# Cross-attention on one core: output weights loaded ahead of keys, a late output tile in another bank, and the order of the key matmuls

### What does this kernel compute?

```python
q = _heads(hidden_states @ to_q_w)
h_txt = _sdpa(q, _heads(ehs_txt @ to_k_w), _heads(ehs_txt @ to_v_w))   # softmax(q k / sqrt(32)) v
...
out = _merge(h_txt) + ...          # the other three branches have no keys
out = out @ to_out_w + to_out_b
out = (out + residual) / RESCALE   # RESCALE = 1.0
```

### Which lines change?

SyncE issues the loads of the output weights in unit 3, ahead of a load of keys, and no longer in unit 4 behind a value store and an input tile. ScalarE copies the second slice of them behind the queries and not ahead of them. Output tile `LATE - 2` goes to the queries' bank and `LATE - 1` to the output bank, where it was the other way round for `LATE - 1`. The first three tiles of the second half of the keys run their first slice right behind the first half's first slice (nine matmuls), and their second slice behind the first half's last.

```diff
--- before.py
+++ after.py
@@ -178,6 +178,10 @@
         V_IN = {0: (6,), 1: (7,), 2: (8,), 3: (9,)}
         WO_UNIT = 4
         WO_DVE = (1, 3)
+
+        def out_bank(j):
+
+            return QBANK if j == LATE - 2 else OBANK
 
         def unit(u):
             return 0 <= u < UNITS
@@ -308,15 +312,16 @@
                                 wait_v_stored(n)
                     load_values(b + 1, g)
                 if u == 4:
+                    for n in range(7, 10):
+                        wait_v_stored(n)
+                    for j in range(2):
+                        load_residual(j)
+                if u == WO_UNIT - 1:
 
                     sp.wait_ge(wo_copied, 16)
                     sp.wait_ge(v_ready, len(V_ORDER))
                     for k in range(G):
                         sp.dma_start(wo_s[:, LO, k, :].bitcast(F32), wo_rows[k]).then_inc(wo_in[k], 16)
-                    for n in range(7, 10):
-                        wait_v_stored(n)
-                    for j in range(2):
-                        load_residual(j)
                 if unit(u + 2 + G):
                     sp.wait_ge(s_ready, 2 * (u + 3))
                     load_keys(u + 2 + G)
@@ -473,10 +478,10 @@
                     exponentials(u + 2, 0)
                 if u == WO_UNIT:
                     wo_hi(0)
-                    wo_hi(1)
                 if unit(u + 3):
                     queries_hi(u + 3)
                 if u == WO_UNIT:
+                    wo_hi(1)
                     wo_hi(2)
                 if unit(u + 2):
                     exponentials(u + 2, 1)
@@ -568,11 +573,11 @@
                 if u == 6:
                     dve.wait_ge(bias_in, 16)
                 if u - 6 >= 0:
-                    output(u - 6, u - 6, OBANK)
+                    output(u - 6, u - 6, out_bank(u - 6))
                 if unit(u + 1):
                     transpose(u + 1, 0)
                 if u == UNITS - 1:
-                    output(LATE - 1, LATE - 1, QBANK)
+                    output(LATE - 1, LATE - 1, out_bank(LATE - 1))
                 if unit(u):
                     attention_lo(u)
                 if unit(u + 2):
@@ -596,25 +601,40 @@
 
         @block.tensor
         def _(pe):
-            def keys(group, ready=None):
-                for k in range(KC):
-                    hi_first = group == 0 and k == 0
-                    for tiles in (PASSES[:1], PASSES[1:]) if hi_first else (PASSES,):
-                        if hi_first and tiles[0] == (HI, HI):
-                            pe.wait_ge(hi_done, 2)
-                        elif group == 0:
-                            pe.wait_ge(lo_done, 2 * k + 2)
-                        for m in range(G):
-                            if k == 0 and group == 1 and m >= 3:
-                                pe.wait_ge(k_moved, m - 2)
-                            for a, c in tiles:
-                                last = nc.tensor.matmul(psum[:, k_banks[group][m], 0:HALF],
-                                                        wk_s[:, a, k, m * P:(m + 1) * P],
-                                                        ctx_s[:, c, k, group * HALF:(group + 1) * HALF],
-                                                        start=k == 0 and (a, c) == PASSES[0],
-                                                        stop=k == KC - 1 and (a, c) == PASSES[2])
-                            if k == KC - 1:
-                                last.then_inc(k_ready, 1)
+            def key_tile(group, k, m, tiles=PASSES):
+                for a, c in tiles:
+                    last = nc.tensor.matmul(psum[:, k_banks[group][m], 0:HALF], wk_s[:, a, k, m * P:(m + 1) * P],
+                                            ctx_s[:, c, k, group * HALF:(group + 1) * HALF],
+                                            start=k == 0 and (a, c) == PASSES[0],
+                                            stop=k == KC - 1 and (a, c) == PASSES[2])
+                if k == KC - 1:
+                    last.then_inc(k_ready, 1)
+
+            AHEAD = 3
+
+            def keys():
+                pe.wait_ge(hi_done, 2)
+                for m in range(G):
+                    key_tile(0, 0, m, PASSES[:1])
+                pe.wait_ge(lo_done, 2)
+                for m in range(G):
+                    key_tile(0, 0, m, PASSES[1:])
+                for m in range(AHEAD):
+                    key_tile(1, 0, m)
+                for k in range(1, KC):
+                    pe.wait_ge(lo_done, 2 * k + 2)
+                    for m in range(G):
+                        key_tile(0, k, m)
+                for m in range(AHEAD):
+                    key_tile(1, 1, m)
+                for k in range(2):
+                    for m in range(AHEAD, G):
+                        if k == 0:
+                            pe.wait_ge(k_moved, m - AHEAD + 1)
+                        key_tile(1, k, m)
+                for k in range(2, KC):
+                    for m in range(G):
+                        key_tile(1, k, m)
 
             def values(n):
                 h, r = V_ORDER[n]
@@ -692,7 +712,8 @@
                                                     pT[rows, :, 32 * j:32 * j + 32], start=i == 0, stop=i == 2)
                 done.then_inc(pv_ready, 1)
 
-            def output(j, bank):
+            def output(j):
+                bank = out_bank(j)
                 if j == 0:
                     pe.wait_ge(v_moved, len(V_ORDER))
                 if j % G == 0:
@@ -700,7 +721,7 @@
                 if bank == QBANK:
                     pe.wait_ge(ql_done, UNITS)
                 elif j >= 1:
-                    pe.wait_ge(out_done, j)
+                    pe.wait_ge(out_done, j - 1 if j == LATE - 1 else j)
                 project(bank, wo_s, j % G, a_s[j // G % 2], first_output=j == 0).then_inc(o_ready, 1)
 
             def last_output(n, k_tiles):
@@ -710,9 +731,9 @@
                     if bank in (SBANK, SBANK + 1):
                         pe.wait_ge(sub_done, 2 * UNITS)
                     elif bank == OBANK:
+                        pe.wait_ge(out_done, LATE)
+                    elif bank == QBANK:
                         pe.wait_ge(out_done, LATE - 1)
-                    elif bank == QBANK:
-                        pe.wait_ge(out_done, LATE)
                     else:
                         pe.wait_ge(al_done, UNITS)
                 done = project(bank, wo_s, m, a_s[(B - 1) % 2], k_tiles, cols)
@@ -722,8 +743,7 @@
             pe.wait_ge(warm_set, 1)
             for i in range(WAKE):
                 nc.tensor.matmul(psum[:, 7, 0:P], warm, warm, start=True, stop=True)
-            keys(0)
-            keys(1)
+            keys()
             pe.wait_ge(lo_done, KV_LOADS)
             values(0)
             values(1)
@@ -745,14 +765,14 @@
                 if unit(u + 3):
                     queries(u + 3)
                 if u - G >= 0 and not unit(u + 3) and unit(u + 2):
-                    output(u - G, OBANK)
+                    output(u - G)
                 if unit(u + 2):
                     scores(u + 2, 1)
                 for n in V_IN.get(u, ()):
                     values(n)
                 if u - G >= 0 and (unit(u + 3) or not unit(u + 2)):
-                    output(u - G, OBANK)
-            output(LATE - 1, QBANK)
+                    output(u - G)
+            output(LATE - 1)
             last_output(0, range(0, G - 1))
             last_output(1, range(0, G - 1))
             attend(UNITS - 1)
```

### What did one profiled run look like?

How to read it: one execution, slowest core, us unless ns; L and a number is a source line. 1 busy time by engine, 2 the same in 40 slices (tenths; PEclk the granted TensorE clock), 3 DMA queues, 4 the chain that set the end, 5 groups by cost and what they waited for, 6 DMA issues and landing times.

```text
span 496.0 us, 13788 instructions
## 1 busy us (share of the span) xinstructions
PE 482.7 (97%) x6033; PEld 410.7 (83%) x6033; DVE 373.3 (75%) x575; ACT 159.8 (32%) x263; POOL 163.5 (33%) x147
## 2 busy tenths in 40 slices
PE   7999999999599999999999999999999999999797
PEld 7999998888488888878888788888888888888686
DVE  5864355888687888878888888888888888878713
ACT  6854123343433233233233233333232232222100
POOL 2081013543643343334433343333433331212100
PEclk9999999999799999999999999999999999999999
DMA  8999212234523344332343244323342333111332
GB/s 292 352 305 361 70 47 80 67 84 120 190 86 92 91 111 125 93 92 92 106 127 92 75 123 124 96 77 104 112 124 77 92 102 90 45 44 56 95 130 106
DMA packets 46341, 58.84 MB, mean 119 GB/s; under 512 B 16458, under 2 KB 26666, under 8 KB 46250
## 3 DMA queue, kind: packets, MB, share of 16 engines
q1 hardware_dynamic: 46282, 57.97, 37.8%
HBM read 42.72 MB, written 16.86 MB: 120 GB/s over the span
## 4 chain that ended last, share of the span: by engine, by line
PE 87%; SPq 4%; DVE 4%; DMA 3%; ACT 1%; issue 1%; POOL 0%; DVEq 0%; ACTq 0%
PE psum L641 52%; PE psum L671 13%; PE psum L690 10%; PE psum L611 6%; PE psum L629 5%; SPq L252 2%; DMA work<-wk 1%; DMA arena<-wo_scratch 1%; SPq L233 1%; DVE work L518 1%; DVE arena L493 1%; DVE smax L516 1%; DVE ssum L524 1%; SPq L227 1%; ACT work L424 1%
## 5 line engine op out<-in xcount | busy, mean ns | idle before, releaser
L641 PE MATMUL psum<-arena 128*128 128x512 f32 (+1 forms) x1215 | 287.5, 389 | 2.8 <-DVE io L555 2.8
L641 PEld LDWEIGHTS psum<-arena 128*128 128x128 f32 x1215 | 223.5, 189 | 45.9 <-DVE io L555 3.0
L368 POOL TENSOR_TENSOR work<-work,ssum 128x616 f32<-128x616 f32 x80 | 97.6, 1220 | 241.8 <-DVE ssum L526 241.8
L424 ACT ACTIVATE work<-work 128x616 f32<-128x616 f32 x80 | 57.7, 721 | 173.5 <-DVE work L518 173.5
L524 DVE TENSOR_REDUCE ssum<-work 128x8 f32<-128x616 f32 x80 | 63.6, 795 | 36.3 <-ACT work L424 35.0
L671 PE MATMUL psum<-arena 128*128 128x308 f32 x480 | 85.7, 314 | 5.3 <-DVE work L518 5.2
L671 PEld LDWEIGHTS psum<-arena 128*128 128x128 f32 x480 | 72.9, 190 | 16.3 <-issue 12.9
L535 DVE STREAM_TRANSPOSE work<-work 128x640 f32<-128x640 f32 x80 | 67.0, 838 | 17.9 <-PE psum L690 17.9
L493 DVE TENSOR_TENSOR arena<-psum,arena 128x512 fp32r<-128x512 f32 (+1 forms) x90 | 57.8, 649 | 28.8 <-ACT arena L428 19.9
L516 DVE TENSOR_REDUCE smax<-psum 128x8 f32<-128x616 f32 x80 | 62.9, 787 | 8.4 <-PE psum L671 8.4
L518 DVE TENSOR_TENSOR work<-psum,smax 128x616 f32<-128x616 f32 x80 | 64.0, 800 | 2.7
(11 more groups left out here) (22 smaller groups left out, 110.1 us busy)
## 6 DMA issues: line engine op xcount, KB each, us to landing
xstage<-xT SPq DMA_DIRECT2D x37, 256.0 KB, 4.0
io<-xT SPq DMA_DIRECT2D x35, 256.0 KB, 4.0
outT<-io SPq DMA_DIRECT2D x35, 256.0 KB, 2.9
arena<-v_scratch SPq DMA_DIRECT2D x96, 40.0 KB
k_scratch<-arena SPq DMA_DIRECT2D x4, 770.0 KB, 6.8
arena<-k_scratch SPq DMA_DIRECT2D x140, 19.2 KB, 2.1
work<-wk SPq DMA_DIRECT2D x8, 320.0 KB, 4.8
work<-wv SPq DMA_DIRECT2D x8, 320.0 KB, 5.2
```

Source lines behind the costliest of these rows:

```text
L368: nc.gpsimd.tensor_tensor(p, p, rows8(ssum, i).unsqueeze(3).broadcast_to([P, TT, 2, KEYS]), ALU.mult).then_inc(norm_done, 1)
L424: nc.scalar.activation(p, p, ACT.Exp, scale=SCALE).then_inc(exp_done, 1)
L641: last = nc.tensor.matmul(psum[:, bank, cols], w[:, a, k, m * P:(m + 1) * P], moving[:, c, k, cols], start=(k == 0 and i == 0), stop=(k == ...
```

### How long did it take before?

| | |
|---|---|
| median of 3 runs | 499.52 us (499.29 to 500.72) |
| the profiled execution's own time | 497.77 us |
| its span in the profile | 496.0 us |
| TensorE matmul (PE) busy | 482.7 us, 97% of the span |
| VectorE (DVE) busy | 373.3 us, 75% |
| ScalarE (ACT) busy | 159.8 us, 32% |
| GpSimd (POOL) busy | 163.5 us, 33% |
| granted TensorE clock, mean of the span | 0.993 |

### What was predicted before the run?

TensorE, busy 97% of the span, was taken to bound the kernel, so its few waits count. Terms 1.3 + 3.2 + 1.8 - 0.3 + 2.7 = 8.7 us, from 499.5 to 490.8 us, range 489.2 to 493.4.

### What happened to the run time?

Run time went down by 1.8%.

The changed kernel takes 490.61 us, the median of 4 runs (490.36 to 490.88), against 499.55 us beside it (4 runs, 499.29 to 500.72). The ratio is 0.9822, 95% interval 0.9804 to 0.984: 8.9 us less. On a second occasion the two stood at 490.35 and 499.16 us, ratio 0.9823 (0.9792 to 0.9855). The kernel before varies more than this shows: sixteen executions on a third occasion had a median of 497.67 us (496.33 to 501.42). Over all 37 timed executions of it the median is 499.16 us, over eight of the changed kernel 490.56.

A forecast was written before the change was run, and what follows sets the result against it.

The forecast's parts named there:

- Nine key matmuls fill the first gap: At the keys, nine matmuls taking 1.29 us move into TensorE's 1.40 us idle gap before the next slice: 1.3 us gained.
- The early output weights cut the wait to about 1.8 us: At the output weights, loads issued at about 117.9 cut TensorE's 5.01 us wait to about 1.8 us, 3.2 less.
- The clock stays at full speed behind the shorter wait: Behind the output weights' wait, the clock stays at 1.00 instead of 0.69 for 6.1 us: about 1.8 us gained.
- The copies between score steps cost 0.3 us: At the output weights, the remaining copies, now between score steps, may cost 0.3 us.
- The late tile gives 2.7 us: Near the end, TensorE's 2.75 us wait for VectorE to empty the bank goes whole: 2.7 us gained.
- The rival: Output weights land late behind small value transfers and denser TensorE gets a lower clock elsewhere: 501 us; slower given 0.01.

### Why the total came out as forecast while two of its terms did not

The main cause of the measured 8.9 us (499.55 to 490.61) is that three waits of TensorE, which is busy for 97% of the span before and 99% after, are gone or shorter: 1.40, 5.01 and 2.75 us became 0.33, 1.84 and none. Executions of the kernel before also lost time to a lower granted clock behind the last of the three, 2.6 us in one of two profiles. With one part of the change undone at a time, the kernel lost 1.0 us (keys), 2.3 to 2.6 (output weights) and 4.2 to 4.5 (late tile), together 7.5 to 8.1 us. From two traces of each kernel (a unit is one step of the loop over 40 units, each with its attention as 32x32 matmuls):

| stretch of TensorE | before | changed | gain |
|---|---|---|---|
| span's start to the first values | 41.21, 41.12 us | 40.13, 39.93 us | 1.1 to 1.2 us |
| attention of unit 5 to that of unit 6 | 16.94, 15.81 | 13.66, 13.10 | 3.3 and 2.7 |
| attention of unit 38 to that of unit 39 | 16.72, 19.32 | 13.88, 13.89 | 2.8 and 5.4 |

The gains of each pair add up to 7.2 and 9.3 us, and the spans differ by 496.0 - 488.8 = 7.2 and 497.7 - 488.3 = 9.4 us, so hardly anything happened elsewhere. The forecast was 8.7 us: 1.3 for the keys, 3.2 + 1.8 - 0.3 for the output weights, 2.7 for the late tile.

- **Nine key matmuls fill the first gap: right, a little large.** The forecast was 1.3 us from filling the wait of 1.40 us for the split of the next slice. The first values start 1.1 to 1.2 us earlier. With the keys alone in the old order the kernel took 491.38 us against 490.35 beside it, 1.0 us; its executions reach from 490.87 to 491.86, those of the changed kernel from 490.02 to 490.89.
- **The early output weights cut the wait to about 1.8 us: right.** It is 1.84 us, from the chain that was forecast: ScalarE copies the queries at 122.63 and no longer at 127.22, of which about 1.1 us is the earlier end of the keys, and VectorE's subtractions and score steps follow. In the forecast the landing of the first slice, near 123, still set the first copy; in the trace it landed by about 119.9, and the copy at 121.87 stood behind ScalarE's own exponentials, which left the wait as forecast. That 3.2 us go was right for the first pair of profiles (5.01 us before). The wait before depends on when the transfer lands: 4.02 us in a second profile, 3.79 with the weights' load and the order of the copies alone put back, and that kernel took 492.94 us, 2.3 to 2.6 more than the changed one.
- **The clock stays at full speed behind the shorter wait, worth 1.8 us: this step failed.** In one profile of the changed kernel it was 0.50 for about 3.4 us behind the 1.84 us wait, and 15 matmuls took 5.19 us and not 3.60: 1.6 us lost, where the kernel before lost 1.7 behind the long wait (6 and 15 matmuls in 1.88 and 4.55 us, against 1.12 and 3.60). In another profile it stayed at 1.00 and they took 3.61. Even there only 0.56 us came of it (13.10 us for the stretch against 13.66), since VectorE was not ready: a wait of 0.75 us at the next scores took its place. The whole stretch was forecast to give 4.7 us, and gave 3.3 and 2.7.
- **The copies between score steps cost 0.3 us: mis-sized.** Where the clock stays up there is a wait of 0.75 us for VectorE at the next scores; where it falls, none is seen. That the copies and the subtractions behind them are all of it was not tested.
- **The late tile gives 2.7 us: the wait was right, the whole too small.** The 2.75 us go, and where the clock had stayed up the stretch gives 2.84. But the prediction took the clock behind that wait as 1.00 from a single profile. In a second profile of the unchanged kernel it fell to 0.50 behind the same 2.75 us, and 54 matmuls took 15.15 us and not 12.56. With the late tile alone put back in its old bank the kernel took 494.85 us, 4.2 to 4.5 more than the changed one, and its executions spread from 493.25 to 496.82: in its profile 2.75 us were wait and 1.6 a lower clock behind it.

So the sum of 8.7 us came near the measured 8.9 by luck, because two misses offset each other. The forecast took back a loss of clock at the output weights, where it mostly stayed or became another wait, and none at the late tile, where one went. For the execution it was worked out from, it was 1.5 us too large: 8.7 against 7.2. A sign of this was there beforehand: the profiled execution took 497.77 us, 1.5 us less than the fastest of those timed beside it, 499.29, so the median held a cost that its trace did not show. Of 33 further executions of the kernel before, the nine with a mean clock of 0.986 had a mean span of 498.9 us and the six with 0.997 one of 495.5.

The rival, that the early weights would land late behind small transfers and a denser TensorE be granted a lower clock elsewhere, did not come about: ScalarE waits for no load of the output weights in any of five traces with the early load, and the changed kernel's mean clock is 0.996 to 1.000 in eight executions, 0.986 to 0.997 before.

What stays open: why the clock falls behind the same wait in some executions only, and in what share of them. Two of the three traces with the 2.75 us wait show it, and two of four traces with the 1.84 us wait. That the part of the 8.9 us beyond the 7.2 is the fall at the last wait rests on those traces and on the spans and clocks, not on a profile of each timed execution. The samples of the kernel before differ too, with medians of 497.67 to 499.55 us. In an attempt to shorten the 1.84 us wait, by VectorE's scores ahead of its first weight subtraction, the waits were 0.78 and 1.39 us, the mean clock 0.999 to 1.000 in four executions and the time 489.63 us. As three of four executions of the changed kernel on another occasion had 0.999 or more with the 1.84 us wait, this does not show that the length of the wait decides.

### What carries over to other kernels?

Compare the profiled execution's time with the timed ones before summing: where it is faster than all of them, as 497.77 us against 499.29 to 500.72 here, a cost may be missing from the trace. A wait of TensorE that looks cheap there may cost about twice its length in other executions, as the 2.75 us did with 2.6 us of slower matmuls behind it. Work that fills a gap or a free bank that removes one is worth its wait in full only where the engine that ended the wait is ready for what follows; look for the next wait on the same engine, as both 0.75 us here and 1.39 us after one more reordering show. A load that several engines' in-order queues stand behind should be issued as soon as its place is free: its landing time varied by 1.1 us between two executions, and the stretch of TensorE with it was 16.94 us in one and 15.81 in the other.

### What did the runs show of the hardware?

- The same wait in the same program was followed by half clock in some executions and not in others: 1.84 us (fell in two traces of four, of which two are of the changed kernel itself, one of each kind) and 2.75 us (two of three, of which two are of the kernel before, one of each kind). In the kernel with waits of only 0.78 and 1.39 us the mean clock was 0.999 to 1.0 in four executions. The Trainium skill, "TensorE: Matmul & The Clock Gate", Part 1, says that the gate's observation does not restart with the kernel, so that the point where the clock changes varies from run to run. The traces agree that it varies, and here far from the kernel's start; that this is the reason, no run here shows.
- The clock can fall after TensorE is busy again: in the kernel with the late tile put back it was 1.00 in the microsecond from 463.00, with TensorE busy throughout since 462.93, and 0.50 from 465.00 on. It can also fall during the wait: in the second profile of the kernel before it was 0.63 in the microsecond from 465.00, in which TensorE did nothing, and 0.50 until 472.00. A low stretch made 54 matmuls 1.6 us longer with the late tile put back, and 2.6 us longer in that profile of the kernel before.
- The five output weight loads took 4.9, 5.6 and 6.4 us from issue to landing (least, median, most) in one profile of the kernel before and 3.7, 4.5 and 5.1 in another. Issued in unit 3 they took 3.1, 5.3 and 6.1 us in the changed kernel.
